# Group loops written out, parameters read in place, output weights' halves kept twice and split in quarters, sum of squares in another PSUM bank

### What does this kernel compute?

```python
x = x + layernorm(mixer(layernorm(x)))        # x: 2 x 512 x 512, float32
x = x + layernorm(ffn(layernorm(x)))

def mixer(h):                                 # 64 heads of 64, 8 groups, state 128
    gate, hbc, dt = split(h @ in_proj.T)
    x_, B, C = split(silu(causal_conv4(hbc) + conv_bias))
    dt = softplus(dt + dt_bias)
    # a scan over 512 positions, per head:
    state = state * exp(-exp(A_log) * dt) + dt * x_ * B
    y = state @ C + D * x_
    y = y * rsqrt(mean(y * y, over a group of 512) + 1e-5) * norm_weight
    return (y * silu(gate)) @ out_proj.T

def ffn(h):                                   # width 1792, weights q * scale
    return (silu(h @ Wg.T) * (h @ Wu.T)) @ Wd.T
```

### What does the change do?

The group loop of every engine becomes a Python loop over eight groups, so all of its code is written out; the loop over pairs in the feed-forward block stays. The tiles `cur` and `cpar` and the copies into them go, and their readers take `tab` and `par` directly. `wo_hi` and `wo_lo` get two places each, chosen by the group's parity; scaling and splitting are done by quarters (`WO_AT`), two in step 2 and two in step 6 of the group before, and the load is issued in step 0 in place of step 2. Tiles 6 to 9 of the projection weights are split one step later. The sum of squares goes to a column of `B_S`, with other waits. A scratch area reserved for dynamic DMA is set to 1024 bytes.

```diff
-SPLIT_AT = [1, 1, 2, 2, 3, 3, 4, 4, 5, 5]
+SPLIT_AT = [1, 1, 2, 2, 3, 3, 5, 5, 6, 6]
+WO_AT = [2, 2, 6, 6]
...
-        wo_hi = sb("wo_hi", [P, CT, DM], F32R, mix)
-        wo_lo = sb("wo_lo", [P, CT, DM], F32R, mix)
+        wo_hi = sb("wo_hi", [P, 2, CT, DM], F32R, mix)
+        wo_lo = sb("wo_lo", [P, 2, CT, DM], F32R, mix)
...
-        cur = sb("cur", [P, NB, 4, NC, HG], F32, mix)
-        cpar = sb("cpar", [P, NB, NPAR], F32, mix)
...
-        def groups(eng, body):
-
-            body(0)
-            with eng.Fori(1, NG - 1) as g:
+        def groups(body):
+
+            for g in range(NG):
                 body(g)
-            body(NG - 1)
...
             def load_wo(g):
-                wait(sp, wo_lo_done, g)
+                wait(sp, wo_lo_done, g * CT)
...
-                        if st == 2:
+                        if st == 0:
                             load_wo(g + 1)
-                    elif st == 1:
-                        sp.wait_ge(wo_lo_done, NG)
-                        for t in range(4):
+                    elif st in (1, 2):
+                        for t in (2 * st - 2, 2 * st - 1):
+                            sp.wait_ge(ip_done, (NU - 1) * NTILE + t + 1)
                             load_x(t)
...
-            def sum_squares(q, changes):
+            def sum_squares(q):
 
                 pe.wait_ge(ysum, q + 1)
-                if in_last_unit(q):
-                    pe.wait_ge(ms_done, q)
-                else:
-                    wait(pe, oacc_done, q)
-                    pe.wait_ge(h_done, changes)
-                nc.tensor.matmul(ssq_bank(q)[:, 0:1], ysq[:, 0:Q], ones[:, 0:1], start=True, stop=True).then_inc(ssq_done, 1)
+                wait(pe, ms_done, q)
+                pe.wait_ge(bt_done, min(q + 2, NU * NC))
+                nc.tensor.matmul(B_S[:, 2 * Q:2 * Q + 1], ysq[:, 0:Q], ones[:, 0:1], start=True, stop=True).then_inc(ssq_done, 1)
...
             def out_project(g, q, changes):
...
-                pe.wait_ge(wo_hi_done, g + 1)
-                pe.wait_ge(wo_lo_done, g + 1)
+                pe.wait_ge(wo_hi_done, (g + 1) * CT)
+                pe.wait_ge(wo_lo_done, (g + 1) * CT)
+                wait(pe, oacc_done, q)
                 if in_last_unit(q + 1):
                     pe.wait_ge(xc_done, NU * NTILE)
-                    pe.wait_ge(oacc_done, q)
...
                 wait(pe, bt_done, q)
+                wait(pe, ms_done, q - 1)
                 nc.tensor.matmul(B_S[:, 0:Q], xc[:, b, 0, s], xc[:, b, 1, s], start=True, stop=True)
...
                         if not (in_last_unit(q) and c > 0):
-                            wait(pe, ms_done, q)
+                            wait(pe, oacc_done, q - 1)
                         nc.tensor.matmul(B_OP[:], btok[:], xw[:].rearrange("p h d -> p (h d)"),
...
-                        if c == NC - 1 and more:
-                            pe.wait_ge(ms_done, q)
                         out_project(g if b or c else g - 1, q - 1, u * (NC - 1) + min(c + 1, NC - 1))
...
+            def split_wo(g, k):
+
                 act.wait_ge(s_woraw, (g + 1) * 16)
-                for k in tiles:
-                    nc.scalar.activation(wo_raw[:, k, :], wo_raw[:, k, :], ACT.Copy,
-                                         scale=cpar[:, 0, PNW + k:PNW + k + 1]).then_inc(wo_scaled, 1)
+                raw = wo_raw[:, k, :]
+                nc.scalar.activation(raw, raw, ACT.Copy, scale=par[:, g, PNW + k:PNW + k + 1]).then_inc(wo_scaled, 1)
+                act.wait_ge(wo_scaled, g * CT + k + 1)
+                wait(act, dt_mm, NB if g == 1 else 0)
+                wait(act, op_done, (g - 1) * NB * NC)
+                nc.scalar.activation(wo_hi[:, g % 2, k, :], raw, ACT.Copy).then_inc(wo_hi_done, 1)
...
-                    if b == 0 and c == 0:
-
-                        wait(act, op_done, q)
-                        act.wait_ge(wo_scaled, (g + 1) * CT)
-                        nc.scalar.activation(wo_hi[:], wo_raw[:], ACT.Copy).then_inc(wo_hi_done, 1)
...
+            def split_wo(g, k):
+                pool.wait_ge(wo_hi_done, g * CT + k + 1)
+                nc.gpsimd.tensor_tensor(wo_lo[:, g % 2, k, :], wo_raw[:, k, :],
+                                        wo_hi[:, g % 2, k, :].bitcast(F32), ALU.subtract).then_inc(wo_lo_done, 1)
...
-                    if b == 0 and c == 0:
-                        pool.wait_ge(wo_hi_done, g + 1)
-                        nc.gpsimd.tensor_tensor(wo_lo[:], wo_raw[:], wo_hi[:].bitcast(F32), ALU.subtract
-                                                ).then_inc(wo_lo_done, 1)
...
-            def copy_params(g, b, u):
...
-                    nc.vector.tensor_copy(cpar[:, b, :], par[:, g, :]).then_inc(cpar_done, 1)
-                nc.vector.tensor_copy(cur[:, b, :, :, :].rearrange("p k c h -> p (k c h)"),
-                                      tab[:, u, :, :, :].rearrange("p k c h -> p (k c h)")).then_inc(cur_done, 1)
...
-                nc.vector.tensor_scalar(rms[:, 0:1], ssq_bank(q)[:, 0:1], 1.0 / GW, EPS, ALU.mult, ALU.add
+                nc.vector.tensor_scalar(rms[:, 0:1], B_S[:, 2 * Q:2 * Q + 1], 1.0 / GW, EPS, ALU.mult, ALU.add
...
-    nc = bacc.Bacc("TRN2", target_bir_lowering=False, num_devices=1)
+    nc = bacc.Bacc("TRN2", target_bir_lowering=False, num_devices=1, dynamic_dma_scratch_size=1024)
```

More of the change, by code:

```diff
@@ L118, in mixer_and_ffn @@
         mix = ExitStack()
-        wo_raw = sb("wo_raw", [P, CT, DM], F32, mix)
         w_hi = sb("w_hi", [P, NTILE, KT, P], F32R, mix)
         w_lo = sb("w_lo", [P, NTILE, KT, P], F32R, mix)
-        wo_hi = sb("wo_hi", [P, CT, DM], F32R, mix)
-        wo_lo = sb("wo_lo", [P, CT, DM], F32R, mix)
+        wo_raw = sb("wo_raw", [P, CT, DM], F32, mix)
+        wo_hi = sb("wo_hi", [P, 2, CT, DM], F32R, mix)
+        wo_lo = sb("wo_lo", [P, 2, CT, DM], F32R, mix)
         w_raw = sb("w_raw", [P, 2, KT * P], F32, mix)
@@ L187, in mixer_and_ffn @@
             sem(n) for n in ("w_hi_done", "w_lo_done", "wo_scaled", "wo_hi_done", "wo_lo_done"))
-        cpar_done, cur_done = sem("cpar_done"), sem("cur_done")
         st_done, xt_done, yd_done, yo_done, dh_done, ssq_done, op_done = (
@@ L252, in in_last_unit @@
             return isinstance(q, int) and q >= (NU - 1) * NC
-        def ssq_bank(q):
-            return bank[0] if in_last_unit(q) else B_OP
         def out_bank(q):
@@ L313, in mixer_and_ffn @@
         wdt_raw = xc[:, 1, 1:3, :].rearrange("p k i -> p (k i)")[:, 0:KT * 3 * NH].rearrange("p (k i) -> p k i", k=KT)
-        wdt_hi, wdt_lo = wo_hi[:, :, 0:3 * NH], wo_lo[:, :, 0:3 * NH]
+        wdt_hi, wdt_lo = wo_hi[:, 1, :, 0:3 * NH], wo_lo[:, 1, :, 0:3 * NH]
         dt_h, a_h, cum_h, ecum_h = dt_e1, dt_abs, dt_raw, dt_ln
@@ L418, in load_down @@
                 sp.dma_start(f_s[:, w], dn_s[i].unsqueeze(0).broadcast_to([P, DM])).then_inc(s_down[i % 2], 16)
-            groups(sp, body)
+            groups(body)
             for t in range(4, NT):
@@ L525, in out_project @@
                 for k in range(CT):
-                    last = split_product(out_bank(q)[:], z_hi[:, k, :], z_lo[:, k, :], wo_hi[:, k, :], wo_lo[:, k, :],
+                    last = split_product(out_bank(q)[:], z_hi[:, k, :], z_lo[:, k, :], wo_hi[:, g % 2, k, :], wo_lo[:, g % 2, k, :],
                                          k == 0, k == CT - 1)
@@ L549, in body @@
                     if not first:
-                        sum_squares(q - 1, u * (NC - 1) + c)
+                        sum_squares(q - 1)
                     pe.wait_ge(m_done, q + 1)
@@ L597, in transpose_x2 @@
                 last.then_inc(x2tp, 1)
-            groups(pe, body)
-            sum_squares(NU * NC - 1, NU * (NC - 1))
+            groups(body)
+            sum_squares(NU * NC - 1)
             transpose_x2(NC)
@@ L698, in first_pass @@
                 if conv:
-                    act.wait_ge(cpar_done, u + 1)
+                    if u == 0:
+                        act.wait_ge(pre_dve, 1)
                     m, back = last_user(n, ACC_SLOTS)
@@ L704, in first_pass @@
                     nc.scalar.activation(acc[:, k % 2, :], bank[BANKS[n]][:], ACT.Identity,
-                                         scale=cpar[:, b, p0 + TAPS - 1:p0 + TAPS], bias=cpar[:, b, p0 + TAPS:p0 + TAPS + 1]
+                                         scale=par[:, u // NB, p0 + TAPS - 1:p0 + TAPS], bias=par[:, u // NB, p0 + TAPS:p0 + TAPS + 1]
                                          ).then_inc(tap0, 1)
@@ L715, in second_pass @@
                     nc.scalar.activation(th[:], acc[:, TILES[n][1] % 2, :], ACT.Tanh, scale=0.5).then_inc(th_done, 1)
-            def scale_wo(g, tiles=range(CT)):
-                act.wait_ge(cpar_done, g * NB + 1)
+            def split_wo(g, k):
                 act.wait_ge(s_woraw, (g + 1) * 16)
-                for k in tiles:
-                    nc.scalar.activation(wo_raw[:, k, :], wo_raw[:, k, :], ACT.Copy,
```

(56 more changed lines are left out.)

### Where does the old version spend its time?

How to read it: one execution, slowest core, us unless ns; L and a number is a source line. 1 busy time by engine, 2 the same in 40 slices (tenths; PEclk the granted TensorE clock), 3 DMA queues, 4 the chain that set the end, 5 groups by cost and what they waited for, 6 DMA issues and landing times.

```text
span 1171.7 us, 20399 instructions
## 1 busy us (share of the span) xinstructions
PE 1111.0 (95%) x5824; PEld 901.5 (77%) x5824; DVE 925.0 (79%) x1432; ACT 647.5 (55%) x1269; POOL 707.2 (60%) x622
## 2 busy tenths in 40 slices
PE   5888999999999999999999999999999799999996
PEld 4667887878788878887888788788877678888885
DVE  6888878788878787878888777878788988888614
ACT  3755565566556556664665656556555445655212
POOL 4266867685777578667858586778665931111323
PEclk9999999999999989999999899999989899999999
DMA  6223312432242224232512331233232322223421
GB/s 225 64 72 108 100 46 73 118 96 64 65 128 78 72 63 125 63 90 63 147 44 77 109 97 45 72 116 106 55 82 59 101 67 87 89 94 99 132 84 72
DMA packets 119707, 103.87 MB, mean 89 GB/s; under 512 B 5616, under 2 KB 99440, under 8 KB 118640
## 3 DMA queue, kind: packets, MB, share of 16 engines
q1 hardware_dynamic: 119664, 103.35, 31.1%
HBM read 100.70 MB, written 2.62 MB: 88 GB/s over the span
## 4 chain that ended last, share of the span: by engine, by line
PE 88%; DVE 4%; issue 4%; POOL 3%; ACT 1%; DMA 0%; SPq 0%; POOLq 0%; ACTq 0%; DVEq 0%
PE bank L438 22%; PE bank L439 22%; PE bank L440 22%; PE bank L556 6%; PE bank L564 5%; PE bank L573 4%; PE bank L540 2%; DVE acc L1090 1%; PE bank L536 1%; PE bank L636 1%; PE bank L635 1%; PE bank L512 1%; POOL ln_rs L906 1%; POOL ysq L972 1%; PE bank L537 1%
## 5 line engine op out<-in xcount | busy, mean ns | idle before, releaser
L438 PE MATMUL bank<-xT_hi,w_hi 128*128 128x512 f32 x640 | 258.7, 404 | 1.8 <-DVE gate L1101 1.8
L440 PE MATMUL bank<-xT_hi,w_lo 128*128 128x512 f32 x640 | 253.7, 396 | 0.0
L439 PE MATMUL bank<-xT_lo,w_hi 128*128 128x512 f32 x640 | 253.4, 396 | 0.0
L1090 DVE SCALAR_TENSOR_TENSOR acc<-bank,cpar,acc 128x511 f32<-128x511 f32 (+2 forms) x288 | 215.1, 747 | 44.4 <-ACT acc L704 37.5
L734 ACT ACTIVATE cumb<-cumb,cur 128x128 f32<-128x128 f32 x512 | 156.1, 391 | 0.8 <-DMA cumb<-cum_dram 0.8
L440 PEld LDWEIGHTS bank<-xT_hi,w_lo 128*128 128x128 f32 x640 | 120.5, 188 | 28.9
L438 PEld LDWEIGHTS bank<-xT_hi,w_hi 128*128 128x128 f32 x640 | 120.4, 188 | 28.7 <-issue 2.7
L439 PEld LDWEIGHTS bank<-xT_lo,w_hi 128*128 128x128 f32 x640 | 120.9, 189 | 26.1
L967 POOL TENSOR_TENSOR zbuf<-ybuf,gate 128x512 f32<-128x512 f32 x64 | 83.0, 1297 | 77.3 <-DVE ybuf L1255 69.0
L715 ACT ACTIVATE th<-acc 128x512 f32<-128x512 f32 x96 | 60.1, 626 | 114.9 <-DVE acc L1090 112.0
L981 POOL TENSOR_TENSOR z_lo<-zbuf,z_hi 128x512 fp32r<-128x512 f32 x64 | 83.8, 1309 | 64.1 <-ACT z_hi L807 64.1
(11 more groups left out here) (153 smaller groups left out, 2461.5 us busy)
## 6 DMA issues: line engine op xcount, KB each, us to landing
cumb<-cum_dram SPq DMA_DIRECT2D x64, 512.0 KB, 5.7
w_raw<-in_win SPq DMA_DIRECT2D x72, 256.0 KB, 3.0
ecum<-ecum_dram SPq DMA_DIRECT2D x96, 128.0 KB, 3.9
wo_raw<-in_wo SPq DMA_DIRECT2D x8, 1024.0 KB, 5.3
f_q<-in_gu_q SPq DMA_DIRECT2D x14, 512.0 KB, 3.3
f_s<-in_gu_s SPq DMA_DIRECT2D x14, 384.0 KB, 4.2
f_q<-in_dn_q SPq DMA_DIRECT2D x14, 256.0 KB, 2.6
f_s<-in_dn_s SPq DMA_DIRECT2D x14, 256.0 KB, 3.3
```

What stands on the lines that cost most here:

```text
L438: nc.tensor.matmul(o, l_hi, r_hi, start=first, stop=False)
L439: nc.tensor.matmul(o, l_hi, r_lo, start=False, stop=False)
L440: return nc.tensor.matmul(o, l_lo, r_hi, start=False, stop=final)
L1090: last = nc.vector.scalar_tensor_tensor(out=acc[:, k % 2, d:L], in0=bank[BANKS[n]][:, 0:L - d], scalar=cpar[:, b, p0 + TAPS - 1 - d:p0 + T ...
```

### How fast was the old version?

| what | value |
|---|---|
| time, median of 3 runs | 1173.49 us (1172.69 to 1174.29) |
| span of the profiled execution (its time outside the profiler is not listed) | 1171.7 us |
| TensorE busy | 1111.0 us (95%) |
| VectorE busy | 925.0 us (79%) |
| GpSimd busy | 707.2 us (60%) |
| ScalarE busy | 647.5 us (55%) |
| share of TensorE in the chain that ended last | 88% |

### What was expected?

TensorE was taken to set the time. Removing 21 us of holes and 12 us of lower clock gives 33 us, plus 1 us for small waits: 1173.5 - 34 = 1139.5 us, 1131 to 1150 in 8 of 10 cases.

### Did it help?

The edit saved 2.6% of the run time.

The changed kernel takes 1142.2 us (median of 4 runs, 1141.79 to 1143.91); the kernel before, beside it, 1173.9 us. The ratio is 0.9737 with a 95% interval of 0.9726 to 0.9749, a gain of 31.7 us. The profiled executions span 1140.6 and 1171.7 us.

The account below looks back on a forecast made before the run.

Parts of the forecast that it names:

- The hole sits between two bodies of the loop and is the branch: Ahead of TensorE's sum-of-squares matmul: the group loop's branch causes the waits, seven boundaries at about 3.0 us, 21 us together.
- The first body, written out, shows no such holes: In the group loop's first body, already straight-line code, TensorE was said to have no instruction-stop holes; no size given.
- the strongest rival: Straight-line code of eight groups stops every engine for instructions, 64 x 1.45 = 93 us, about 1232 us; held unlikely, slower 0.04.
- TensorE sets the time, and the other engines follow it: In a 130 us loop window TensorE is busy 127.11 us, VectorE 105.44, GpSimd 97.38, ScalarE 79.39, so TensorE sets the time.
- The clock behind the holes, 12 us: TensorE's granted clock falls after each sum-of-squares hole, costing 1.7 us of work time, some 12 us over seven boundaries.
- The split in pieces moves little: Output weights' split runs in quarter pieces, so GpSimd holds up less at a time; counted under little movement, no size.
- The token matmuls now need the mean square read first: Next step's token matmuls must wait for the mean square read; TensorE waited only 0.7 us for it in its old place.
- The waits for GpSimd's squares, 8.5 us: TensorE's waits for GpSimd's squares, 8.5 us, were left standing, as the sum of squares still follows them.
- The parameter copies: The copies leave VectorE, which is not the limit; counted under little movement, no size.

### Why the size was right and the cause was wrong

**The main cause.** The gain comes from GpSimd's low-half pass over the output weights no longer being one long instruction early in the group. That instruction of 2048 columns took 4.61 us, and VectorE's add of two SBUF tiles, 0.69 us by itself, took 3.40 us under it (2.79 in the first group). VectorE then read the output bank, the PSUM bank that the output product and the sum of squares share, 2.7 us later, and TensorE's sum of squares, which writes that bank, stood 2.9 us (3.1 in the first group), once in each of eight groups. Behind each of these holes TensorE ran at a lower granted clock (0.50 to 0.67 over the next 3.0 us). With nothing changed but that pass cut into four instructions at the same place, the kernel took 1141.85 us against 1172.96; the whole change took 1142.2 against 1173.9. With the pass left at a quarter in seven of the groups, it took 1139.18 us, the hole of the untouched group stayed at 3.12 us and the others fell to 0.17 or to nothing.

**"The hole sits between two bodies of the loop and is the branch": wrong, and the step that failed.** The prediction put seven boundaries at 3.0 us each because the one hole it looked at, at 312.9 us, seemed to lie at a boundary. It lay two steps behind one, and there were eight such holes, not seven: the first at 90.5 us and the last at 867.3 us lie in the two bodies that were written out before too, and the 110 us between them only said "once per group". With the loops alone written out the kernel took 1173.33 us against 1174.27, ratio 0.9996 (0.9986 to 1.0006), and TensorE's eight holes kept 23.0 us in all. The word issue had been read as the instruction stream; it was a wait for VectorE's read of the bank, which ended 0.1 us before the matmul started.

**"The first body, written out, shows no such holes": wrong.** It has one of 3.12 us. That sentence was used against the strongest rival, that straight-line code would make every engine stop for instructions, at 93 us in all. The rival did not come either: with the loops written out alone the time stayed. What would have shown both errors was the start times of the eight holes.

**"TensorE sets the time, and the other engines follow it": right in the main, wrong at the holes.** It was busy for 127.11 of 130 us, and what the change gained was its idle time and its clock. But once in a group it followed VectorE, which was busy for only 105.44 of these 130 us: a busy share did not show that the delay of one operation of VectorE by 2.71 us became a hole of 2.89 us.

**The clock behind the holes, 12 us: right in kind, too small.** The same matmuls were busy for 1111.0 us before and 1094.0 us after, 17.0 us less. The mean granted clock of the profiled executions was 0.976 before and 0.991 after, which on 1111.0 us makes an estimated 17 us too. The forecast took one hole's 1.7 us times seven. Over the 3.0 us behind each of the eight holes the granted clock was between 0.50 and 0.67; the hole that it took has 0.62, and four of them have 0.50.

**"The split in pieces moves little": wrong.** It was named, put down as less time held at once, and given no price. With the sum of squares put back into the output bank and the rest of the change kept, the kernel still took 1143.94 us (ratio 0.9746).

**"The token matmuls now need the mean square read first, a wait that was only 0.7 us in its old place": wrong in size.** These matmuls, the first of the next step, write the bank from which the mean square is now read. The wait is 9.3 us in 14 places. But it isn't a cost of the bank alone: with the sum of squares back in its old place, 8.7 us of waits for the convolution's last tile stand at the same matmul, and with the bank changed alone only 1.5 us. What makes VectorE late there in the changed schedule was not tried. The waits for GpSimd's squares, 8.5 us, which the prediction left standing, did stand: 7.2 us after.

**The sum.** 23.3 us of holes and 17.0 us of busy time, 40.3 us, against 33 forecast; given back are the 9.3 us, so the span fell by 31.1 us (the time outside the profiler by 31.7). That is near the 34 forecast by luck: two errors of size cancel, and the holes went because the change also cut and moved GpSimd's pass, not because of the loops to which the forecast gave them. Moving the sum of squares alone was worth 0.9818 (1151.93 us): it takes away the hole but not the hold, and TensorE then waited 9.4 us for the state and 4.9 us for the output bank. So this move and the cut of the pass are alternatives rather than terms of a sum. The parameter copies stayed in the kernel with four instructions, which lost nothing by it against the whole change; they were not tried alone.

**The hold itself.** Under one GpSimd instruction of 4.61 us the add ended 0.56 us after it, 3.40 us in all; under four instructions of 1.3 us and more it ended 0.54 us after the one that ran when it started, 1.32 us in all. The Trainium skill, "SBUF — State Buffer", says in the section "Who interferes with whom" that a VectorE instruction with two SBUF inputs contends with a GpSimd instruction that reads SBUF, and in the section "SBUF: two separate sides" that whichever of the two starts first has the shared ports for its whole instruction while the other waits. The trace agrees, and for GpSimd too: its instruction next in line behind the add took 1.77 us in place of 1.3.

### What carries over to other kernels?

Before a hole is given to a loop's branch, list the start times of all holes of its kind and look for one in straight-line code; then look at what every engine finished just before the hole ends. A long GpSimd instruction over SBUF can delay the critical engine through VectorE, with two links between them and no row of waits that names it: look at the longest duration of VectorE's operations with two SBUF inputs beside their median (3.40 beside 0.69 us here). Cutting such an instruction into pieces at the same place can be the whole remedy, though GpSimd itself takes longer (5.52 us for 4.61).

### What did the runs show of the hardware?

Writing out six passes of a hardware loop on all five engines was worth nothing that can be measured: with that alone changed the kernel took 1173.33 us, ratio 0.9996 (0.9986 to 1.0006).

A hole does not always bring the lower clock. Before, the granted clock was 0.62 over the 3.0 us behind the hole of 2.89 us at 312.9 us, and 0.50, the lower of the two levels (1.2 of 2.4 GHz), over the 3.0 us behind the hole at 423.3 us. Behind the first hole, 3.12 us long at 90.5 us, it was 0.67 over the next 3.0 us. With the pass cut to a quarter in seven groups, that first hole was left, 3.12 us long as before (91.7 to 94.8 us), and was followed by full clock:

```profile
core 0: us, PE busy (x), PEclk, DMA share, GB/s
92.00:94.00 2.00, 0.00 (x0) 1.00 0.00 0
94.00:98.00 4.00, 3.15 (x28) 1.00 0.03 6
98.00:104.00 6.00, 6.00 (x31) 1.00 0.63 175
```

With the pass in four instructions at its old place, and a hole of 1.1 us in each group, the clock stayed at full through all of them:

```profile
core 0: us, PE busy (x), PEclk, DMA share, GB/s
...
80.00:862.00 782.00, 773.20 (x4351) 1.00 0.32 87
```

So of the 31.1 us of span about half, 17.0 us, was clock and not idle time, and as much came back although holes of 1.1 us remained (TensorE busy for 1091.1 us there, against 1111.0 before). Why the single hole of 3.12 us kept its clock is open.
